# Transformer block on 8 cores: the first eight query heads of a cross-attention prepared one row tile at a time, their pads cleared on ScalarE, and the last down weights loaded later

## What was changed

Five things change.

- VectorE writes the first eight heads' rounded values straight from `x` into their slots, a tile at a time, then the same 128 columns into `xn`, then the remainder, and then normalises the other 384 columns.
- ScalarE makes the copies of the first eight heads by tile, and TensorE turns them by tile, with two `keep_warm` matmuls ahead of each tile.
- The pads of all slots are cleared by ScalarE after the last down product of the sublayer before; GpSimd cleared them after the second inverse root.
- There are fewer `keep_warm` matmuls: 14 and two per tile in place of 24 ahead of the first turn, two in place of three ahead of the first scores, and three in place of seven around the first turn of the maxima.
- The two transfers of `wdn` also wait for the first and the ninth score of `cross_own`.

```diff
--- before.py
+++ after.py
@@ -366,9 +366,10 @@
         vx_ok = signal("vx_ok", 1)
         kt_ok = signal("kt_ok", PAIRS)
         kx_ok = signal("kx_ok", PAIRS)
-        qh_ok = signal("qh_ok", 2, 1)
-        ql_ok = signal("ql_ok", 2, 1)
-        qd_ok = signal("qd_ok", 2, 1)
+        xf_ok = signal("xf_ok", NT)
+        qh_ok = signal("qh_ok", NT + 1, 1)
+        ql_ok = signal("ql_ok", NT + 1, 1)
+        qd_ok = signal("qd_ok", NT + 1, 1)
         qp_ok = signal("qp_ok", 1, 1)
         qt_ok = signal("qt_ok", NU, 2)
         qT_ok = signal("qT_ok", NU, 2)
@@ -536,6 +537,7 @@
             mix_weights(1)
             sp.wait_ge(*xw_ok(1, 1))
             for f in range(2):
+                sp.wait_ge(*xs_ok(1, 1 + f * NPAIR // 2))
                 sp.dma_start(v("wdn")[:, f * F3:(f + 1) * F3, :],
                              a["wd"][f * HALF3:(f + 1) * HALF3, :].rearrange("(f p) d -> p f d", p=P)).then_inc(wd3_in.sem, 16)
             for h in range(COPIES):
@@ -1018,17 +1020,26 @@
                 kx, vx, qst = v("kx"), v("vx"), v("qst")
 
                 def turn(u, done):
-                    if u == 0 and done is qt_ok:
-                        pe.wait_ge(*qp_ok(0, 1))
-                    if u in (0, 2) and done is qt_ok:
-                        pe.wait_ge(*ql_ok(0, u // 2 + 1))
-                        pe.wait_ge(*qd_ok(0, u // 2 + 1))
+                    if u == 2 and done is qt_ok:
+                        pe.wait_ge(*ql_ok(0, NT + 1))
+                        pe.wait_ge(*qd_ok(0, NT + 1))
                     for p in range(2):
                         pr = 2 * u + p
                         for qt in range(QT):
                             src = qst[:, qt, 2 * pr:2 * pr + 2, :].rearrange("p h s -> p (h s)")
                             mm = pe.transpose(ps[:, 7, p * S + qt * P:p * S + (qt + 1) * P], src, ident)
                     mm.then_inc(done.sem, 1)
+
+                def turn_first():
+
+                    pe.wait_ge(*qp_ok(0, 1))
+                    for qt in range(QT):
+                        keep_warm_until(6, (2, ql_ok(0, qt + 1)))
+                        pe.wait_ge(*qd_ok(0, qt + 1))
+                        for p in range(2):
+                            src = qst[:, qt, 2 * p:2 * p + 2, :].rearrange("p h s -> p (h s)")
+                            mm = pe.transpose(ps[:, 7, p * S + qt * P:p * S + (qt + 1) * P], src, ident)
+                    mm.then_inc(qt_ok.sem, 1)
 
                 def score(m, h):
                     u, p, qt = m // 4, m % 4 // 2, m % 2
@@ -1091,10 +1102,9 @@
                             mm = pe.transpose(ps[:, 7, columns(dd * QT + qt)], v("ox%d" % (g % 2))[:, dd, columns(qt)], ident)
                     mm.then_inc(ot2_ok.sem, 1)
 
-                keep_warm_until(6, (5, fin_ok(0, 1)), (4, mv_ok(2, 1)), (7, mv_ok(2, NT)), (5, xn_ok(2, NT)), (1, qh_ok(0, 1)))
+                keep_warm_until(6, (5, fin_ok(0, 1)), (4, mv_ok(2, 1)), (5, mv_ok(2, NT)))
+                turn_first()
                 keep_warm(6, 2)
-                turn(0, qt_ok)
-                keep_warm(6, 3)
                 scores(0)
                 scores(1)
                 turn(1, qt_ok)
@@ -1104,9 +1114,9 @@
                 pe.wait_ge(*m3_ok(0, MCOLS))
                 pe.wait_ge(*vx_ok(0, 1))
                 key_masks(0)
-                keep_warm_until(6, (2, qT_ok(0, 2)), (3, ml_ok(0, 1)))
+                keep_warm_until(6, (1, qT_ok(0, 2)), (1, ml_ok(0, 1)))
                 turn(0, qm_ok)
-                keep_warm(6, 2)
+                keep_warm(6, 1)
                 scores(AHEAD - 1)
                 for j in range(NJ + 2):
                     u, s = j // KT, j % KT
@@ -1309,10 +1319,11 @@
             feed3()
 
 
-        def first_heads(h):
-
-            return (xn[:, 0:NT, 0:2 * GH * XD].rearrange("p t (h r d) -> p t h r d", h=2, d=XD)[:, :, h, :, :],
-                    v("qst")[:, :, 0:2 * GH, :].rearrange("p t (r h) s -> p t r h s", h=2)[:, :, :, h, :])
+        def first_heads(tile, t):
+            return tile[:, t, 0:2 * GH * XD].rearrange("p (h r d) -> p h r d", h=2, d=XD)
+
+        def first_slots(t, part):
+            return v("qst")[:, t, 0:2 * GH, part * XD:(part + 1) * XD].rearrange("p (r h) s -> p h r s", h=2)
 
         def later_heads(t, h):
 
@@ -1617,11 +1628,12 @@
 
             def cross():
                 act.preload_act_table_set("exp_and_others")
-                act.wait_ge(*qh_ok(0, 1))
-                for h in range(2):
-                    _, slots = first_heads(h)
-                    ins = act_copy(slots[:, :, :, XD:2 * XD], slots[:, :, :, 0:XD])
-                ins.then_inc(qd_ok.sem, 1)
+                act.wait_ge(*d_ok(0, NT))
+                act_copy(v("qst")[:, :, :, 3 * XD:XSLOT], v("powc")[:, 0:1].unsqueeze(2).unsqueeze(3)
+                         .broadcast_to([P, NT, XH, XSLOT - 3 * XD]), scale=0.0).then_inc(qp_ok.sem, 1)
+                for t in range(NT):
+                    act.wait_ge(*qh_ok(0, t + 1))
+                    act_copy(first_slots(t, 1), first_slots(t, 0)).then_inc(qd_ok.sem, 1)
 
                 def later():
 
@@ -1631,7 +1643,7 @@
                             heads, slots = later_heads(t, h)
                             ins = act_copy(slots[:, :, :, 0:XD].bitcast(F32R), heads)
                     ins.then_inc(qh_ok.sem, 1)
-                    act.wait_ge(*qh_ok(0, 2))
+                    act.wait_ge(*qh_ok(0, NT + 1))
                     for t in range(NT):
                         rest = v("qst")[:, t, 2 * GH:, :]
                         ins = act_copy(rest[:, :, XD:2 * XD], rest[:, :, 0:XD])
@@ -2129,18 +2141,21 @@
                                       v("rden")[:, :].unsqueeze(2).broadcast_to([P, QT * 2 * XR, XD]), ALU.mult)\
                        .then_inc(on_ok.sem, 1)
 
+                dve.wait_ge(*d_ok(0, NT))
                 for t in range(NT):
-                    normalised(2, t, t)
-                dve.wait_ge(*xn_ok(2, NT))
-                for h in range(2):
-                    heads, slots = first_heads(h)
-                    ins = dve.tensor_copy(slots[:, :, :, 0:XD].bitcast(F32R), heads)
-                ins.then_inc(qh_ok.sem, 1)
-                dve.wait_ge(*qh_ok(0, 1))
-                for h in range(2):
-                    heads, slots = first_heads(h)
-                    ins = dve.tensor_tensor(slots[:, :, :, 2 * XD:3 * XD], heads, slots[:, :, :, 0:XD], ALU.subtract)
-                ins.then_inc(ql_ok.sem, 1)
+                    mean, root = mv[:, t, 0:1], rstd[:, t:t + 1]
+                    dve.wait_ge(*rstd_ok(2, t + 1))
+                    dve.tensor_scalar(first_slots(t, 0).bitcast(F32R), first_heads(x, t), mean, root, ALU.subtract, ALU.mult)\
+                       .then_inc(qh_ok.sem, 1)
+                    dve.tensor_scalar(first_heads(xn, t), first_heads(x, t), mean, root, ALU.subtract, ALU.mult)\
+                       .then_inc(xf_ok.sem, 1)
+                    dve.wait_ge(*qh_ok(0, t + 1))
+                    dve.wait_ge(*xf_ok(0, t + 1))
+                    dve.tensor_tensor(first_slots(t, 2), first_heads(xn, t), first_slots(t, 0), ALU.subtract)\
+                       .then_inc(ql_ok.sem, 1)
+                    rest = slice(2 * GH * XD, D)
+                    dve.tensor_scalar(xn[:, t, rest], x[:, t, rest], mean, root, ALU.subtract, ALU.mult)\
+                       .then_inc(xn_ok.sem, 1)
                 dve.wait_ge(*small_in(0, 48))
                 for m in range(AHEAD):
                     maxima(m)
@@ -2500,15 +2515,13 @@
             def cross():
                 pool.wait_ge(*hl_ok(0, F0))
                 norm(2)
-                pool.wait_ge(*x_ok(1, 1))
-                pool.memset(v("qst")[:, :, :, 3 * XD:XSLOT], 0.0).then_inc(qp_ok.sem, 1)
 
                 def added(g):
                     pool.wait_ge(*on_ok(0, g + 1))
                     residual(pool, g).then_inc(xo_ok.sem, 1)
 
 
-                pool.wait_ge(*qh_ok(0, 2))
+                pool.wait_ge(*qh_ok(0, NT + 1))
                 for t in range(NT):
                     for h in range(2):
                         heads, slots = later_heads(t, h)
```

## The computation

```python
def _layernorm(x, axis=-1, eps=1e-05):
    m = jnp.mean(x, axis=axis, keepdims=True)
    v = jnp.var(x, axis=axis, keepdims=True)
    return (x - m) / jnp.sqrt(v + eps)

def _L1_xattn_ref(q, k, v, start_pos, mask):      # 32 query heads of 16, 8 key heads
    xq = q.reshape(b, s, N_KV_HEADS, N_REP, HEAD_DIM)
    xk = k.reshape(b, t, N_KV_HEADS, HEAD_DIM)
    xv = v.reshape(b, t, N_KV_HEADS, HEAD_DIM)
    scores = jnp.einsum('bsgrd,btgd->bgrst', xq, xk) / math.sqrt(HEAD_DIM)
    scores = scores + mask
    probs = jax.nn.softmax(scores.astype(jnp.float32), axis=-1).astype(q.dtype)
    out = jnp.einsum('bgrst,btgd->bsgrd', probs, xv)
    return out.reshape(b, s, N_HEADS * HEAD_DIM)
...
x = x + _L0_ffn_ref(_layernorm(x, axis=-1), ...)
x = x + _L1_xattn_ref(_layernorm(x, axis=-1), ctx_1024, ctx_1024, 0, mask_SxS2_ff0)
...
x = x + _L3_xattn_ref(_layernorm(x, axis=-1), ctx_1024, ctx_1024, 0, mask_SxS2_ff0)
x = x + _L3_ffn_ref(_layernorm(x, axis=-1), L3_ffn_w_gate, L3_ffn_w_up, L3_ffn_w_down)
```

## The kernel as it stood

| | before |
|---|---|
| time, median of 2 runs | 361.26 us (360.96 to 361.57) |
| the profiled execution | 361.53 us, its slowest core's span 359.8 us |
| spans of the eight cores | 356.4 to 359.8 us, granted clock 1.000 to 0.986 |
| busy: PE / DVE / ACT / POOL | 92% / 59% / 51% / 25% |
| chain that ended last: PE / DVE / ACT / issue / POOL | 68% / 16% / 7% / 5% / 4% |

### One profiled run, no edit

One profiled execution on the slowest core, in us unless ns is written; L12 is line 12 of the kernel. 1 busy time (PEld: TensorE's weight loads), 2 busy tenths in 40 slices (PEclk: granted clock), 3 DMA queues, 4 the chain that ended last, 5 costly groups with the idle time before them and its releaser, 6 DMA issues.

```text
span 359.8 us, 5936 instructions; the slowest of 8 cores (356.4 to 359.8 us)
## 1 busy us (share of the span) xinstructions
PE 331.2 (92%) x2203; PEld 213.3 (59%) x2203; DVE 211.6 (59%) x575; ACT 184.5 (51%) x322; POOL 91.7 (25%) x172
## 2 busy tenths in 40 slices
PE   6899999997999999999999979999998789999986
PEld 4686567765899965544443445665554545556344
DVE  7756557477567566867768333786342646865131
ACT  2484588475555433589999820365324105852010
POOL 7702224865234325001010144400030500001000
PEclk9998799999999999999999999999999999999999
DMA  6999998050000009990000000320000190000000
GB/s 176 315 264 285 331 263 156 1 206 2 1 2 0 2 1 281 331 348 8 2 2 1 2 0 2 108 100 1 2 0 2 48 327 34 2 2 3 0 0 15
DMA packets 12532, 32.56 MB, mean 91 GB/s; under 512 B 1348, under 2 KB 5076, under 8 KB 12248
## 3 DMA queue, kind: packets, MB, share of 16 engines
q1 hardware_dynamic: 12196, 32.17, 30.0%
q10 hardware_dynamic: 308, 0.02, 0.1%
HBM read 32.06 MB, written 0.13 MB: 89 GB/s over the span
## 4 chain that ended last, share of the span: by engine, by line
PE 68%; DVE 16%; ACT 7%; issue 5%; POOL 4%; DVEq 0%; POOLq 0%; ACTq 0%
PE ps L553 10%; PE ps L954 5%; PE ps L1040 4%; PE ps L1272 3%; PE ps L1082 3%; PE ps L851 3%; PE ps L1226 3%; PE ps L979 3%; PE ps L1172 3%; PE ps L1030 3%; PE ps L1053 2%; DVE stats L1768 2%; PE ps L1293 2%; PE ps L1157 2%; PE ps L873 2%
## 5 line engine op out<-in xcount | busy, mean ns | idle before, releaser
L553 PE MATMUL ps<-identr 128*128 128x512 f32 x314 | 96.0, 428 | 10.1 <-POOL sel L2556 2.7
L553 PEld LDWEIGHTS ps<-identr 128*128 128x128 f32 x314 | 55.3, 192 | 30.5 <-issue 3.3
L2111 DVE CUSTOM_DVE_ANT_0 junk<-ps,mask_q 128x512 bf16<-128x512 f32 x64 | 41.2, 688 | 14.3 <-PE ps L1040 14.3
L1660 ACT ACTIVATE px<-ps 128x1024 f32<-128x1024 f32 x32 | 32.7, 1021 | 4.4 <-PE ps L1065 3.4
L1040 PE MATMUL ps<-kx,qt 64*128 64x512 f32 x64 | 24.5, 462 | 0.9
L1065 PE MATMUL ps<-qm,kx 64*128 64x512 f32 x64 | 24.3, 466 | 0.1
L1082 PE MATMUL ps<-px,vx 128*32 128x256 f32 x256 | 20.0, 385 | 0.5 <-ACT px L1660 0.5
L2329 POOL TENSOR_SCALAR ve<-mv 128x1 f32<-128x1 f32 (+1 forms) x16 | 5.7, 353 | 52.2 <-DVE mv L1769 42.5
L2373 POOL TENSOR_TENSOR u<-sp 128x384 f32<-128x384 f32 x6 | 5.3, 891 | 49.2 <-DVE sp L1980 49.2
L1040 PEld LDWEIGHTS ps<-kx,qt 64*128 64x128 f32 x64 | 10.0, 184 | 13.3 <-issue 6.5
L1352 ACT ACTIVATE ps<-maskk 128x1024 f32<-128x1024 f32 x14 | 14.4, 1029 | 3.7 <-DVE qst L2111 3.3
(11 more groups left out here) (354 smaller groups left out, 764.7 us busy)
## 6 DMA issues: line engine op xcount, KB each, us to landing
wg<-in_wg SPq DMA_DIRECT2D x2, 1792.0 KB, 15.0
wu<-in_wu SPq DMA_DIRECT2D x2, 1792.0 KB, 24.0
wdn<-in_wd SPq DMA_DIRECT2D x2, 1792.0 KB, 12.9
mw<-in_mw SPq DMA_DIRECT2D x2, 1552.0 KB, 7.9
dq<-in_dq SPq DMA_DIRECT2D x1, 2816.0 KB, 26.5
gq<-in_gq SPq DMA_DIRECT2D x1, 2752.0 KB, 19.0
uq<-in_uq SPq DMA_DIRECT2D x1, 2752.0 KB, 17.2
rw<-in_rw SPq DMA_DIRECT2D x2, 758.0 KB
```

What stands on the lines that cost most here:

```text
L553: pe.matmul(ps[:, bank, :].rearrange("p (n q) -> p n q", q=P), identr[:, :], identr[:, :].unsqueeze(1).broadcast_to([P, 4, P]), start=True ...
L1660: act.activation(v("px%d" % (j % 4))[:, :, :], ps[:, bank:bank + 2, :], ACT.Exp).then_inc(px_ok.sem, 1)
L2111: dve.tensor_tensor_reduce(v("junk")[:, i % 2, :], ps[:, bank, :], mask, 1.0, -3.0e38, ALU.add, ALU.max, place).then_inc(xm_ok.sem, 1)
```

## Timing with the edit

Change in run time: -0.39%.

| | before | after |
|---|---|---|
| time, median | 361.42 us (360.61 to 361.67, 10 runs) | 359.96 us (358.19 to 361.01, 11 runs) |
| the profiled execution, span of its slowest core | 361.53 us, 359.8 us | 359.96 us, 358.2 us |
| spans of cores whose granted clock was 1.000 | 356.4 and 356.5 us | 354.7 us |
| spans of all eight | 356.4 to 359.8 us | 354.7 to 358.2 us |

The ratio is 0.9961, 95% interval 0.9947 to 0.9975: 1.4 us less. The metric takes the slowest core, and which core that is depends on the granted clock of each; cores at full clock compare more exactly, and there the gain is 1.8 us.

The account below looks back on a forecast made before the run. The prediction took the serial chain of waits at the second attention's start, where TensorE has no useful work, as what the change shortens: 361.3 - 1.7 (first scores) - 0.4 (turn of the maxima) = 359.2 us, range 357.8 to 361.0.

Parts of the forecast that it names:

- The collision: Second tile's norm of 512 columns: its 1.14 us, against 0.55 for the first tile, read as contention with GpSimd's pad clearing.
- First scores 1.7 us earlier: Start of the second attention: first scores near 138.9 us in place of 140.63, through less work behind the second inverse root.
- The saving on the transposes: Behind the second tile's remainder: two transposes wait in place of four, saving about 0.3 us.
- The turn of the maxima, 0.4 us: Maxima's remainder ready at 146.8 us, turn starting at 147.38 behind unused matmuls; fewer of them give about 0.4 us.
- Carried to the end: Attention loop, TensorE and VectorE in lockstep: a shift at its start should be carried to its end.
- The clearing on ScalarE: Pad clearing moved to ScalarE: about 1 us, falling into that engine's idle time.
- The clock: Loop's start or last-ending core: fewer unused matmuls lower TensorE's clock, costing a few microseconds at half speed; end near 363 us.

## Review

### Why the prediction was right, and where its terms were off

**The cause of the gain.** The prediction was 359.2 us, 2.1 less than before, with a range of 357.8 to 361.0. The time fell from 361.42 to 359.96 us, and on cores at full clock from 356.5 to 354.7. The 1.8 us all arise at the start of the second attention, in the 13 us before its long loop over the heads, and are carried to the end. They have three sources. Clearing the pads on ScalarE, where GpSimd had done it beside a norm of VectorE, gave 0.6 us as the only change to the kernel before, and 0.9 as the last part of the change. The split by tile gave 0.4 us as the only change; as the last part it would be worth the 0.7 that the others leave of 1.8, a difference and not a kernel that was run. Taking four unused matmuls away around the first turn of the maxima gave 0.5, with the pads on either engine. So in the same place the removed collision of GpSimd and VectorE gives more than the finer tiling that the change is built around, but of the 1.3 us of the two 0.3 belongs to neither alone. The later down weights gave nothing: issued as before, they left the stretch from the last mixture's statistics to the last quantisation at 64.03 us.

**The collision was read rightly.** The prediction took the second tile's norm of 512 columns, 1.14 us beside the first tile's 0.55, for contention with GpSimd's pad clearing in the same microsecond. With only the clearing moved to ScalarE the norm took 0.55 us. The Trainium skill (SBUF — State Buffer, "Who interferes with whom") says that some VectorE operations, `tensor_scalar` among them, can take a port pair that they share with GpSimd, and that one of the two is then blocked, not slowed. The traces agree that the norm is the one held up and that it ends behind the clearing: with the pads back on GpSimd a norm of 384 columns took 1.23 us in place of 0.47 and ended 0.21 us after the clearing did, and the norm of 512 columns before ended 0.28 us after it. Both are less than the norm takes alone (0.47 and 0.55), so that it stood still all the while is not shown. They differ from the Trainium skill in who wins: by it the pair goes to whoever issues first, and here the norm of 384 columns shows its start 0.07 us ahead of the clearing and still waited.

**First scores 1.7 us earlier: it was 1.3.** The prediction took 2.1 us from the second tile's inverse root to the end of its remainder down to 0.75, and 0.3 more off the transposes behind it. The mechanism was right, but this term was mis-sized in the part behind the root. The prediction had 0.75 us from the root to the end of the second tile's remainder; it was 1.27 (133.54 to 134.81 on a core at full clock). Two things were missed. VectorE was still at the first tile's other 384 columns when the root was ready: the prediction only made sure that these columns of the second tile fit before the first maximum. That cost 0.28 us, and with the 384 columns of both tiles put last the second tile started 0.24 earlier, and the loop ended 0.2 to 0.3 earlier. And three operations of 128 columns were counted at 0.2, 0.2 and 0.25 us with 0.1 of waits; they show 0.34, 0.34 and 0.29 and took 0.99 from the first start to the last end. Against that stands 0.19 us that the prediction did not count, and that was luck: the second root itself came earlier, beside a shorter operation of VectorE. The saving on the transposes was 0.30, as forecast: 0.18 for two transposes less, and 0.12 because they now start 0.05 us behind the remainder in place of 0.17. Together: 2.09 - 1.27 + 0.30 + 0.19 = 1.31.

**The turn of the maxima, 0.4 us: it was 0.5.** The turn is the four transposes of the first row maxima. The prediction saw it wait behind unused matmuls, and that was right. The turn used to start 0.58 us after its operand was ready, now 0.05 us, and with the matmuls put back the loop ended 0.5 us later.

**Carried to the end: yes.** The gain was 1.81 us at the turned maxima, 1.79 at the loop's last residual and 1.8 in the span, on cores at full clock. Nothing in the 62 us of the loop gave any of it back. The clearing on ScalarE took 1.06 us and did fall into idle time: that engine had nothing else to do for the 3.4 us behind it.

**The clock.** The prediction feared that with fewer unused matmuls the granted clock would fall at the loop's start or on the core that ends last. At the loop's start it did not: in the 15 us from the second tile's statistics all eight cores were at 1.00, as before. At the loop's end and just behind it, it did: between 72 and 80 us behind these statistics it was at 0.50 for about 3 us on one core of the kernel before and on five of the kernel after, one of these the core that ended last. On two of the five the fall came ahead of the loop's last residual and made it 0.3 and 0.2 us late. So not every core kept the 1.8 us. In the profiled executions the slowest core gained 1.6 us (359.8 to 358.2) and the mean core 1.1 (357.5 to 356.4); and on another chip 22 of 104 cores in 13 executions of the kernel before, but 8 of 80 in 10 executions of the kernel after with the down weights issued early, had a mean clock of 0.998 or more. With the four matmuls around the maxima put back five cores fell at the loop's end as well, so these are not the cause; whether the fewer matmuls ahead of the first transposes are, or only the shift in time, stays open. The fear was thus right in kind and wrong in place and size: some tenths of a microsecond, where it had a few microseconds. The metric's gain, 1.4 us (interval 0.9 to 1.9), fits 1.8 less such falls, but is too coarse to show them.

### What to carry to other kernels

When one of two equal operations takes twice as long, look for what GpSimd does in that microsecond before making the operation smaller: moving a clearing of 0.95 us to an idle engine was worth 0.6 us here as the only change, and splitting the work by tile 0.4. When a chain is cut into pieces, put on the chain's engine only what the next piece needs, and everything else behind the last piece, not between the pieces. Unused matmuls that stand between a ready operand and its use are on the path; count them from the operand's end to the start of its reader.

### What the hardware showed beyond that

A small operation of VectorE costs more than its share of a large one: for the norm, 128 columns took 0.34 us, 384 took 0.47 and 512 took 0.55. A quarter of the columns is thus over half of the time. Neighbours in a row overlap a little: the operation behind one of 128 columns, if it had nothing to wait for, started 0.25 or 0.26 us after its own start.

GpSimd's addition of eps ahead of the second root took 0.48 us beside the norm of 512 columns in the kernel before, and 0.30 or 0.31 us in the versions in which VectorE does 128 columns at that moment. With only the clearing moved, the root ended as late as before (2.13 us behind the start of the second tile's statistics, in place of 1.96 with the split). So VectorE's long norm seems to hold up GpSimd in turn; that this is the same collision is argued, not tested by itself.

With the pads back on GpSimd TensorE did nothing for 2.1 us ahead of the first transposes (from about 132.5 to 134.6 us on cores 0 and 2), as its unused matmuls waited for the pads. In the 15 us from the second tile's statistics the granted clock stayed at 1.00 on six cores; on two it fell to its lower level. With the split as the only change, where TensorE stands idle in the same way, it was six and two again; with the pads on ScalarE or without the split no core fell there. These are the stretches of core 2 and of core 0 with the pads back (stretch, its length, busy time and count of PE, of its weight loads, of DVE, ACT and POOL, granted clock, DMA share, GB/s):

```profile
132.00:134.00 2.00, 0.56 (x3) 0.12 (x1) 1.85 (x6) 0.31 (x1) 1.34 (x4) 1.00 1.00 335
134.00:136.00 2.00, 1.34 (x7) 1.09 (x8) 1.90 (x5) 0.31 (x1) 0.52 (x1) 0.99 1.01 294
136.00:138.00 2.00, 2.00 (x9) 1.06 (x7) 0.03 (x1) 1.53 (x5) 0.00 (x0) 0.50 1.03 308
```

```profile
132.00:134.00 2.00, 0.46 (x2) 0.02 (x1) 1.85 (x6) 0.31 (x1) 1.35 (x4) 1.00 0.94 231
...
136.00:138.00 2.00, 1.78 (x13) 0.99 (x11) 0.47 (x1) 1.75 (x6) 0.10 (x1) 1.00 0.95 296
```

0.50 is 1.2 GHz. On core 2 the copy of the turned maxima started 12.77 us behind the start of the second tile's statistics in place of 12.22 on core 0: 0.55 us for one such fall, which the cores without it did not pay. With the split as the only change the two cores with a fall were 0.6 to 0.7 us late at this mark (13.35 and 13.39 beside 12.70 to 12.74).
